# Causal masks of three attentions: from mask matmuls to masked position scores, and to mask matmuls on quarters of the array

**Profile.** The page is one execution under the profiler, slowest core; times in us unless marked ns, Lnnn a source line. Parts: engine busy times, 40 slices in busy tenths (PEclk is TensorE's granted clock), DMA queues, the critical chain, the costliest instruction groups (busy, mean ns, idle before and its releaser), DMA issues.

```text
span 2552.8 us, 34468 instructions
## 1 busy us (share of the span) xinstructions
PE 2313.2 (91%) x13614; PEld 1561.8 (61%) x13634; DVE 1210.9 (47%) x2314; ACT 919.4 (36%) x2490; POOL 581.2 (23%) x594
## 2 busy tenths in 40 slices
PE   6885999998899799899999999699987899989999
PEld 5773667677577464433566657588863488744555
DVE  5764322147588473676334411400016466767442
ACT  2211222233575271565332322122213465525331
POOL 1543222231100101213354410233212100043110
PEclk9986999999899999999999999599998999999999
DMA  5015888860001000301000000433216733110000
GB/s 173 1 34 226 315 319 316 327 217 11 1 2 55 0 2 0 136 1 34 1 1 1 1 1 1 138 99 98 94 44 257 297 150 137 55 29 1 9 9 17
DMA packets 75671, 230.34 MB, mean 90 GB/s; under 512 B 9359, under 2 KB 52757, under 8 KB 65142
## 3 DMA queue, kind: packets, MB, share of 16 engines
q1 hardware_dynamic: 68470, 211.28, 22.4%
q0 software_dynamic: 7040, 16.86, 2.0%
HBM read 182.64 MB, written 46.87 MB: 90 GB/s over the span
## 4 chain that ended last, share of the span: by engine, by line
PE 45%; DVE 5%; ACT 1%; POOL 1%; DMA 1%; issue 1%; POOLq 0%; ACTq 0%; DVEq 0%; SPq 0%
PE psum L237 25%; PE psum L3796 6%; PE psum L2042 2%; PE psum L2047 2%; PE psum L3811 2%; PE psum L2058 2%; PE psum L2901 1%; PE psum L2073 1%; PE psum L3458 1%; POOL small L3114 1%; DVE stats L269 1%; PE psum L2038 1%; DVE x L1319 1%; PE psum L3209 0%; PE psum L2891 0%
## 5 line engine op out<-in xcount | busy, mean ns | idle before, releaser
L237 PE MATMUL psum<-arena 128*128 128x256 f32 (+5 forms) x2620 | 682.6, 419 | 11.1 <-ACT arena L247 3.9
L237 PEld LDWEIGHTS psum<-arena 128*128 128x128 f32 (+1 forms) x2624 | 477.1, 184 | 207.3 <-issue 120.4
L279 POOL TENSOR_SCALAR x_moments<-x_moments 128x4 f32<-128x4 f32 x48 | 12.4, 259 | 836.6 <-DVE x_moments L272 836.2
L1491 PE MATMUL psum<-arena 128*128 128x352 f32 (+1 forms) x640 | 187.7, 472 | 13.3 <-issue 6.1
L2136 DVE TENSOR_REDUCE small<-psum 128x4 f32<-128x1024 f32 (+1 forms) x112 | 137.0, 1223 | 115.8 <-PE psum L2047 65.6
L1299 POOL DMA_INDIRECT l_out<-arena,slot_tables x76 | 75.2, 990 | 406.2 <-ACT arena L1569 232.3
L2109 ACT ACTIVATE arena<-psum,small 128x128 f32<-128x128 f32 (+1 forms) x384 | 149.1, 414 | 49.8 <-DVE small L2136 49.8
L3796 PE MATMUL psum<-arena 128*128 128x512 bf16 x752 | 165.1, 379 | 1.0
L1598 DVE TENSOR_TENSOR arena<-arena,psum 128x352 f32<-128x352 f32 x72 | 37.5, 521 | 232.2 <-ACT arena L1547 232.2
L1491 PEld LDWEIGHTS psum<-arena 128*128 128x128 f32 (+1 forms) x640 | 104.9, 183 | 69.7 <-issue 19.2
L2147 DVE COPY arena<-psum 128x512 f32<-128x512 f32 x224 | 143.4, 680 | 1.7 <-PE psum L2058 1.5
(11 more groups left out here) (380 smaller groups left out, 3736.6 us busy)
## 6 DMA issues: line engine op xcount, KB each, us to landing
arena<-L_ffn_w_in SPq DMA_DIRECT2D x40, 2176.0 KB, 9.0
arena<-L_ffn_W_in SPq DMA_DIRECT2D x16, 1024.0 KB, 7.7
positions<-arena SPq DMA_DIRECT2D x16, 1024.0 KB, 5.2
arena<-positions SPq DMA_DIRECT2D x16, 1024.0 KB, 8.2
arena<-l_out SPq DMA_DIRECT2D x16, 512.0 KB, 8.0
positions<-arena SPq DMA_DIRECT2D x16, 512.0 KB, 5.2
arena<-positions SPq DMA_DIRECT2D x16, 512.0 KB, 9.1
l_out<-arena SPq DMA_DIRECT2D x2, 2048.0 KB, 13.1
```

Of the source, the lines that this page charges most:

```text
L237: last = nc.tensor.matmul(out, lhsT, rhs, start=(n == 0), stop=(n == len(pairs) - 1))
L1491: mm = self.k.nc.tensor.matmul(bank[rows, 512 * i:512 * i + self.half], self.rowsT[j % 2][:, c, rows], w[b][:, c, at:at + self.half], star ...
```

**Old kernel.**

| what | value |
|---|---|
| median time | 2558.61 us |
| the profiled execution: time, span | 2554.07 us, 2552.8 us |
| TensorE busy (share of the span) | 2313.2 us (91%) |
| VectorE, ScalarE, GpSimd busy | 1210.9, 919.4, 581.2 us |
| projection of the positions' stage | about 1937 to 2020 us |
| attention of the positions' stage | about 2020 to 2216 us |
| evictions of areas by VectorE, 32 of 512 and 32 of 256 columns | 683 and 419 ns each |
| mask matmuls in the whole kernel | 224, first 655.4, last 2206.7 us |

**Computes.**

```
P = jnp.einsum('hrd,bhjd->bhrj', rel_pos_emb[:, :Tx], k)
pos_score = jnp.take_along_axis(P, dist[None, None, :, :], axis=2)   # dist = max(i - j, 0)
att = (jnp.einsum('bhid,bhjd->bhij', q, k) + pos_score) * (1.0 / math.sqrt(HD))
att = jnp.where(causal[None, None], att, -jnp.inf)
att = jax.nn.softmax(att, axis=-1)
y = jnp.einsum('bhij,bhjd->bhid', att, v)
```

**Modification.** The positions' attention has no mask matmuls any more: its first score matmul in each bank starts the accumulation. Its mask is added to the position scores in the staging slots: VectorE adds it while it evicts its two banks, and GpSimd adds it to the tails of ScalarE's two banks, before the store. After loading, GpSimd caps the first column of each loaded tile. In the other two attentions the mask is put by four matmuls of 64 x 64 quarters of the array, and columns that need no mask are left out. One constant more is loaded at the start.

```diff
 def pe_score(self, h):
-        for s in range(2):
-            last_keys = bank[:, 512 * s:512 * s + 512].rearrange("p (h l) -> p h l", l=L)[:, :, L - P:L]
-            nc.tensor.matmul(last_keys, k.ident_bf, k.causal.unsqueeze(1).to_broadcast([P, 512 // L, P]), start=True, stop=True,
+        last_keys = bank.rearrange("p (s h l) -> p s h l", s=2, l=L)[:, :, :, L - P:L]
+        for s, rows, half, mask in ((0, 0, 0, k.causal), (1, 1, 0, k.causal_crossed), (0, 1, 1, k.causal),
+                                    (1, 0, 1, k.causal_crossed)) if self.positions is None else ():
+            rows, half, at = slice(64 * rows, 64 * rows + 64), slice(64 * half, 64 * half + 64), 64 * half
+            nc.tensor.matmul(last_keys[half, s, :, at:P], k.ident_bf[rows, rows],
+                             mask[rows, at:P].unsqueeze(1).to_broadcast([64, 512 // L, P - at]), start=True, stop=True,
                              skip_group_check=True)
...
-                                  self.kT[strip, c, P * keys[0]:P * keys[0] + L], start=False, stop=True, skip_group_check=True)
+                                  self.kT[strip, c, P * keys[0]:P * keys[0] + L],
+                                  start=self.positions is not None and at % 512 == 0, stop=True, skip_group_check=True)
...
 def position(self, t, a, h):
-        self.k.pe.wait_ge(self.pos_loaded[b % 2], 4 * (b // 2) + 4)
+        self.k.pe.wait_ge(self.capped, b + 1)
...
 def empty_area(self, n, engine):
-                copied(self.k, engine, self.area(n)[:, 2 * s * dist:2 * s * dist + 2 * dist],
-                       use.bank(u)[:, 0:2 * dist], 0.25).then_inc(use.empties(u), 1)
+                out, scores = self.area(n)[:, 2 * s * dist:2 * s * dist + 2 * dist], use.bank(u)[:, 0:2 * dist]
+                if engine == "act":
+                    last = copied(self.k, engine, out, scores, 0.25)
+                else:
+                    last = self.k.nc.vector.scalar_tensor_tensor(
+                        out.rearrange("p (n r) -> p n r", n=2), scores.rearrange("p (n r) -> p n r", n=2), 0.25,
+                        self.later[:, T - dist:T].unsqueeze(1).to_broadcast([P, 2, dist]), ALU.mult, ALU.add)
+                last.then_inc(use.empties(u), 1)
...
+    def cap_first_column(self, b):
+        k = self.k
+        k.pool.wait_ge(self.pos_loaded[b % 2], 4 * (b // 2) + 4)
+        for loaded in self.wide[b % 2] + self.narrow[b % 2]:
+            last = k.nc.gpsimd.tensor_scalar(loaded[:, 0:1], loaded[:, 0:1], self.cap, None, ALU.min)
+        last.then_inc(self.capped.up(), 1)
+
+    def mask_area(self, n):
+        k, dist, use = self.k, self.dist(self.areas[n][1]), self.uses
+        by_act = [u for u in self.area_use[n] if use.by(u, "act")]
+        k.pool.wait_ge(*use.emptied(by_act[-1]))
+        tails = self.area(n)[:, 0:8 * dist].rearrange("p (s e n r) -> p s e n r", s=2, e=2, n=2)[:, :, 1, :, dist - P:dist]
+        k.nc.gpsimd.tensor_tensor(tails, tails, self.later[:, P:T].unsqueeze(1).unsqueeze(1).to_broadcast([P, 2, 2, P]),
+                                  ALU.add).then_inc(self.masked.up(), 1)
...
 def pool(self):
+        for n in range(len(self.areas)):
+            self.mask_area(n)
+        for b in range(2):
+            self.cap_first_column(b)
         self.bias.pool(self.uses.emptied(self.bias_use))
+        for b in range(2, B):
+            self.cap_first_column(b)
         self.product.pool()
...
 def sp(self):
+            sp.wait_ge(self.masked, n + 1)
             nc.sync.dma_start(k.positions[b][a][c], self.area(n)).then_inc(self.stored[n % self.SLOTS].up(), 16)
...
 def begin(k, first):
-    for out, src in ((k.tables, d["tables"]), (k.head_scale, d["head_scale"])):
+    for out, src in ((k.tables, d["tables"]), (k.head_scale, d["head_scale"]), (earlier_crossed, d["earlier_crossed"])):
```

More of the change, by code:

```diff
@@ L194, in __init__ @@
         self.head_scale = head_scale[:, :]
-        causal = sb("causal", [P, 2 * P], BF16)
-        self.ident_bf, self.causal = causal[:, 0:P], causal[:, P:2 * P]
+        causal = sb("causal", [P, 3 * P], BF16)
+        self.ident_bf, self.causal, self.causal_crossed = causal[:, 0:P], causal[:, P:2 * P], causal[:, 2 * P:3 * P]
         self.z_rows = nc.dram_tensor("z_rows", (TILES * P, D), F32).ap()
@@ L3372, in __init__ @@
         self.w, self.wo = weight(s[0], 1024, DC, 3 * D), weight(k.small, 512, DC, D)
-        self.bo, cols = s[0][:, 3328:3584], s[0][:, 3584:3590]
+        self.bo, cols = s[0][:, 3328:3584], s[0][:, 3584:3591]
         self.bv = cols[:, 4:6]
+        self.later = s[0][:, 3600:3856]
+        self.cap = cols[:, 6:7]
         self.q = [s[n].rearrange("p (c t) -> p c t", c=DC) for n in (1, 2)]
@@ L3385, in __init__ @@
         self.fetch = Fetch(k, (self.w, by_chunk(d["L3_attn_W"])), (self.wo, by_chunk(d["L3_attn_Wo"])),
-                           (self.bo, d["L3_attn_bo"].to_broadcast([P, D])), (cols, d["L3_attn_cols"]), (rel, d["L3_attn_rel"]))
+                           (self.bo, d["L3_attn_bo"].to_broadcast([P, D])), (cols, d["L3_attn_cols"]), (rel, d["L3_attn_rel"]),
+                           (self.later, d["later"]))
         self.norm = Norm(k)
@@ L3412, in __init__ @@
         self.bias_in = k.counter("query_bias_scaled", "pool").reserve(1)
+        self.masked = k.counter("positions_masked", "pool").reserve(len(self.areas))
+        self.capped = k.counter("first_column_capped", "pool").reserve(B)
         self.stored = [k.loads(f"positions_stored{n}", len(self.areas) // self.SLOTS) for n in range(self.SLOTS)]
@@ L3987, in begin @@
     x_loaded = [k.loads(f"x_loaded{g}", 1) for g in range(GROUPS)]
-    constants, tables_in = k.loads("constants_loaded", 3), k.counter("constants_set", "pool").reserve(3)
-    masks_in = k.counter("masks_written", "dve").reserve(2)
+    constants, tables_in = k.loads("constants_loaded", 4), k.counter("constants_set", "pool").reserve(3)
+    masks_in = k.counter("masks_written", "dve").reserve(3)
     k.fourier_loaded, k.zeroed = k.loads("fourier_loaded", 2), k.loads("zeroed", 2)
-    zeros = k.slab[8][:, 2816:3072]
+    zeros, earlier_crossed = k.slab[8][:, 2816:3072], k.slab[8][:, 2688:2816]
     nc.gpsimd.memset(k.ones_wide, 1.0).then_inc(tables_in.up(), 1)
@@ L4021, in begin @@
     nc.vector.tensor_scalar(k.causal, k.earlier, -4e9, None, ALU.mult).then_inc(masks_in.up(), 1)
+    nc.vector.tensor_scalar(k.causal_crossed, earlier_crossed, -4e9, None, ALU.mult).then_inc(masks_in.up(), 1)
     k.pe.wait_ge(masks_in)
@@ L4076, in layouts @@
     earlier = np.triu(np.ones((P, P)), 1)
+    o["earlier_crossed"] = np.roll(earlier, P // 2, 0).astype(f)
     restart = np.tile((np.arange(256) % 32 != 0)[None], (P, 1))
@@ L4134, in layouts @@
     o["L3_attn_bo"] = a["L3_attn_b_proj"][None]
-    o["L3_attn_cols"] = np.concatenate([columns(a["L3_attn_b_attn"]), ], 1)
+    o["L3_attn_cols"] = np.concatenate([columns(a["L3_attn_b_attn"]), np.where(np.arange(P) > 0, -4e9, 3e38)[:, None]],
+                                       1).astype(f)
+    o["later"] = np.concatenate([np.zeros((P, P)), -4e9 * earlier[::-1]], 1).astype(f)
     rel = a["L3_attn_rel_pos_emb"].transpose(0, 2, 1)
```

**Effect.** Change in run time: -0.57%.

The changed kernel took 2546.0 us (median of 8 runs, 2541.19 to 2553.1) against 2560.41 us for the kernel before in the same series: ratio 0.9943, 95% interval 0.9932 to 0.9953, so 14 us less. Measured again in another series the ratio was 0.9953 (0.9936 to 0.9970).

A forecast was written before the change was run, and what follows sets the result against it. The prediction took TensorE to bound the positions' attention. Its terms: 2558.6 - 17 (masks removed) + 2 (moved work, cap, start) - 2 (quarters) = 2541.6 us; it predicted 2542 us, between 2534 and 2551.

The forecast's parts named there:

- 1.4 us taken off for a wrong reason: Positions' attention: VectorE stays just below TensorE's pace, so 17 us was counted instead of 18.4.
- The gain in the attention: Positions' attention: removing mask matmuls gives back 32 x 0.31 + 16 x 0.53 = 18.4 us, counted as 17.
- evictions with a second operand: Projection before the positions' attention: VectorE's two-operand addition of 256 columns takes 424 ns like the plain eviction, so free.
- GpSimd's 32 additions: Projection: 512-column additions, about 1.2 us each, buffered by four slots; the slower case, 38 us fully exposed, would give 2579 us.
- the 2 us charged: Cost of moved work: 2 us for the last areas, the cap the first position transposes await, and the longer start.
- the quarters bring 2 us in the other attentions: First-layer and third attention: weight loads already wait for VectorE's copies, so quarter-array masks bring little, 2 us together.

**Why the prediction was right in sum, and where its terms missed.**

The main cause of the outcome, shown by leaving things out: the positions' attention is paced by TensorE, and its mask matmuls stood in that pace. With the masks of this attention left out and nothing in their place, the kernel took 0.9943 of its time before (0.9924 to 0.9962), as much as the whole change (0.9943, 0.9932 to 0.9953); with only the other two attentions' masks put on quarters of the array it took 0.9992 (0.9980 to 1.0003). The forecast was 2542 us, 17 us less than before, and the time 2546.0 us, 14.4 us less. That it came so near is in part luck: 1.4 us taken off for a wrong reason cover a part of the term that was too large.

- The gain in the attention was forecast as 18.4 us, cut to 17: each mask slot, from the masks' start to the first score, times its number. This is the term that was mis-sized. A batch entry lost 1.84 us, not 2.30, which is 14.7 us over eight; the attention as a whole, with the wait for the first cap, became 14.1 us shorter. The entry lost less because a score matmul follows the transposes 0.09 us later than a mask did, in five units of six. With the masks left out and no work moved a batch entry takes the same 21.58 us, so the missing part is no cost of the moved work. The slot was read between two starts and priced as if what stands behind the mask would move up by all of it. Why scores follow transposes later than masks do stays open.
- The 1.4 us that I took off because VectorE would come close to setting the pace had the wrong reason. In the changed kernel, over 150 us of the attention, TensorE was busy all the time and VectorE for 113 us, at a granted clock of 1.00 (busy us of TensorE, weight loads, VectorE, ScalarE, GpSimd, then clock, DMA share, GB/s):

```profile
2036.00:2186.00 150.00, 150.00 (x1815) 124.47 (x1812) 113.22 (x168) 97.73 (x461) 16.52 (x32) 1.00 0.35 131
```

- That evictions with a second operand would cost nothing: right, 683 ns before and after for 512 columns, 419 ns for 256. The Trainium skill, "VectorE: DVE Perf Modes", section "Mode 2×_2P — use both read ports for one tensor", gives the ground: the double rate for one source needs both read ports on SBUF, and PSUM has one, so an eviction from PSUM has no such double rate to lose. This trace agrees, with 683 ns for both forms.
- That GpSimd's 32 additions would stay off the path: right. They take 1270 ns each (1.2 us was the estimate) and 40.0 us in all, but the projection grew by 0.9 us. The moved work cost some 1.8 us against the 2 us charged: 0.9 us in the projection, and 0.9 us at the attention's start, nearly all of it the wait of 0.82 us for the first cap. Against the attention with the masks left out and no work moved, another 0.8 us went at the first odd unit, at a lower granted clock, which the kernel before had there as well.
- That the quarters bring 2 us in the other attentions: the size fits, 2 us by the time with the quarters alone (from nothing to 5 us by its interval); the reason was wrong. I read from one wait of 0.33 us for VectorE's copies that VectorE limits the first-layer attention. In the kernel before the same 0.33 us stand ahead of such loads where they wait for no engine (PEld: weight loads):

```profile
725.85 0.85 PEld L2058 LDWEIGHTS psum<-ident,arena 128*128 128x128 f32 x8 [0.33 <-issue]
```

  From 676 to 800 us, in this attention, TensorE was busy for all of the 124 us and VectorE for 107.2. The batch period fell from 18.18 to 17.91 us with the quarters, so TensorE paces this attention. Only the wide masks of even tiles gained: their slots fell from 0.53 to 0.34 us. The narrow ones fell from 0.31 to 0.23 us and also start some 0.1 us later after the transposes, so nothing is left.
- Not foreseen: 2.7 us given back after the attention, with a granted clock of 0.90 instead of 0.92 in the 88 us of the stage that follows. It shows, as 2.6 to 3.0 us, in all four profiles of kernels without any mask matmul in the positions' attention, and in neither of the two with the full ones; with one-column masks there it is 1.0 us. Why is open.

The quarters, wide and narrow, can be read in the first-layer attention's timeline, before and then after:

```profile
680.86 1.08 PE L2073 MATMUL psum<-arena 128*32 128x128 f32 x32
681.88 0.61 PE L2038 MATMUL psum<-causal 128*128 128x512 bf16 x2
682.41 1.16 PE L2042 MATMUL psum<-arena 32*128 32x128 f32 x16
683.50 1.09 PE L2058 MATMUL psum<-ident,arena 128*128 128x128 f32 x8
684.43 0.38 PE L2038 MATMUL psum<-causal 128*128 128x256 bf16 x2
684.75 1.13 PE L2042 MATMUL psum<-arena 32*128 32x256 f32 x8
```

```profile
681.76 1.08 PE L2077 MATMUL psum<-arena 128*32 128x128 f32 x32
682.77 0.40 PE L2040 MATMUL psum<-causal 64*64 64x512 bf16 x4
683.11 1.16 PE L2045 MATMUL psum<-arena 32*128 32x128 f32 x16
684.20 1.09 PE L2062 MATMUL psum<-ident,arena 128*128 128x128 f32 x8
685.22 0.30 PE L2040 MATMUL psum<-causal 64*64 64x256 bf16 x4
685.45 1.13 PE L2045 MATMUL psum<-arena 32*128 32x256 f32 x8
```

From transposes to narrow scores it was 684.75 - 683.50 = 1.25 us before and is 685.45 - 684.20 = 1.25 us after; from value products to wide scores it was 682.41 - 680.86 = 1.55 us and is 683.11 - 681.76 = 1.35 us.

**What to carry to other kernels.**

An instruction in TensorE's stream can be worth less than the distance from its start to the next one's: 1.84 us a batch entry here, where the distances added up to 2.30. Ask what the next one will cost when it follows the one before it directly, best at a place in the trace where such a pair already stands. A single wait does not tell which engine paces a stage; each engine's busy time over many batch entries does, with the period of an entry before and after a change. Work moved into an earlier stage was nearly free here, where the engines that took it idled (40.0 us of additions, 0.9 us of time), but its last piece stands at the border of the stages and was paid, with 0.82 us.

**What the hardware showed that was not expected.**

- After full-array transposes, matmuls on part of the array began later than the masks on the whole array. TensorE's weight loads (PEld) in the changed kernel, and then with a pair of one-column masks put ahead of the scores:

```profile
2087.49 0.90 PEld L2062 LDWEIGHTS psum<-ident,z 128*128 128x128 f32 x8
2088.56 0.97 PEld L2045 LDWEIGHTS psum<-arena 32*128 32x128 f32 x16 [0.17 <-issue]
```

```profile
2085.39 0.91 PEld L2065 LDWEIGHTS psum<-ident,z 128*128 128x128 f32 x8
2086.26 0.21 PEld L2044 LDWEIGHTS psum<-causal 128*128 128x128 bf16 x2
```

The load of a 32-row strip begins after 0.17 us in which the loader idles; the load of a whole bfloat16 mask begins at once, while the transposes still run. The type of the weights alone is not the reason: in the first-layer attention bfloat16 quarters came later too, 1.02 us after the transposes began where full masks came after 0.93 us. What holds the load back was not tried apart.
- The weight loads of the transposes are the cheap ones among the float32 loads of 128 columns, and the number of rows is not the reason. In the changed kernel, 2020 to 2216 us (busy us, mean ns, idle before):

```profile
L2062 PEld LDWEIGHTS psum<-ident,z 128*128 128x128 f32 x384 | 44.0, 142 | 1.7 <-issue 1.5
...
L2045 PEld LDWEIGHTS psum<-arena 32*128 32x128 f32 x512 | 37.8, 187 | 14.3 <-issue 7.9 <-ACT z L2113 3.8 <-DVE arena L3513 0.9
...
L237 PEld LDWEIGHTS psum<-small,zT 128*128 128x128 f32 x61 | 11.5, 190 | 1.5
```

A strip's load takes 187 ns, a 128 x 128 load of the matmuls that follow the attention 190 ns, one of a transpose 142 ns. The Trainium skill, "TensorE: Matmul & The Clock Gate", section "LDWEIGHTS (loading the stationary operand)", says that a 32 x 128 load takes the same time as a 128 x 128 one; the trace agrees between the strip and the plain matmul, with 187 and 190 ns.
- A stage's granted clock can differ with the code ahead of it: with the same code of its own, the 88 us from the next stage's first matmul ran at a mean of 0.92 in the two kernels with full masks in the positions' attention and at 0.90 in the others. Against the kernel before, the changed one lost 2.7 us there, a fifth of what the change gained.
